# Perceiver block on one core: K products by block pairs, two projections on split operands, the first expert's rows by one-hot products

## The chip, the cores and the metric

The kernel runs as one program on 1 core of a Trainium2 chip. The metric is the device time of one execution in microseconds; before the change it is 798.98 us (median of 3 runs, 798.91 to 799.65).

## What is computed

The inputs are `x` (4 batches, 128 latent tokens, 512 features) and a context of 4 x 2048 x 512. Three residual steps follow each other, each on a layer norm of `x`, all in float32:

```python
x = x + xattn(_layernorm(x), ctx)   # 16 heads of 32; the softmax is over the 128 QUERIES (axis 1), for every key
x = x + attn(_layernorm(x))         # 16 heads, two groups of 64 tokens; the result's (h, t, d) axes are mixed by a reshape
x = x + ffn(_layernorm(x))          # 8 experts 512 -> 1024 -> 512, each token goes to its argmax expert only
```

In `xattn`, `k = ctx @ Wk + bk` and `v = ctx @ Wv + bv` are taken of all 4 x 2048 context rows, which is most of the work.

## The kernel before, in words

**Products on split operands.** A float32 product is made of two kinds. Where an operand pair was split into a rounded part (`..._hi`, type fp32r) and the rest (`..._lo`), a product is three fp32r matmuls: hi x hi, hi x lo, lo x hi. K and V of the context and the experts' second product work so; the others (Q, the local attention, the output projection, the experts' first product) are single float32 matmuls.

**The main loop.** `BLK` = 8 blocks of `SB` = 256 context rows per batch are 16 tiles `t` of 128 keys. TensorE's order is written out by hand in `batch(n, first)`: iteration `t` does `scores(n, t)` (K of tile t against all queries, into four banks), one piece of projection, and `weigh(n, t - 1)` (the weighted V of the tile before). The piece is `project_k(n, b)` at even `t` (block `b = t // 2 + 1`: 48 matmuls of 256 columns, line 991) and `project_v(n, b)` at odd `t` (24 matmuls of 512 columns, line 1005). So K of a block is made two iterations before the first scores that need it. Batches 1 to 3 start at `t = -3`, so that the end of one batch runs in the next one's order.

VectorE takes the maxima of a tile's scores (line 649), ScalarE makes the 16 exponentials (line 478), and `scores(n, t + 1)` waits until those of tile `t` have left the four banks. VectorE also moves K and V out of their banks (lines 631, 640). GpSimd scales V (line 386) and makes `ctx_lo` (line 371) after ScalarE's `ctx_hi` (line 488), two blocks ahead. Two buffers hold context blocks.

**Local work of the batch before.** In the iterations of batch n, `local(n - 1, place)` puts in the output projection (`AT_WO`, line 1103), layer norm, local Q and K, local scores and local V (`AT_S`, lines 1063 and 1070), and so on up to the router's logits. For the last batch the same runs alone in `local_last`, where TensorE fills waits with products of the identity (`idle_matmuls`).

**The experts.** Routing counts tokens per expert with small products. GpSimd scatters each token's row (`x_row`: normed row, residual row, factor, token number) to its slot in DRAM (line 430); slots that stay free were filled with blanks before (`blank_tile`, 32 DMAs on SP's queue, spread over all batches). Then SP loads a tile of slots for each expert (`load_slots`, line 307). TensorE runs `transpose_x(k)`, `down(k - 1)`, `up(k)` in turn for the 8 experts and one tile of overflow (k = 8), whose place is worked out on VectorE (the plan, lines 861 to 883) and read by SP with register loads. SP loads weights into three buffers: w1 of expert k when the hidden rows of k - 3 are split, w2 when the result of k - 3 is made. ScalarE's `split_w2(k + 1)` (line 545) stands ahead of `split_hidden(k)` (line 553) on its queue.

## Time and profile before

| | |
|---|---|
| median of 3 runs | 798.98 us |
| the profiled execution: its own time / its span | 794.61 / 792.9 us |
| mean granted TensorE clock (share of full) | 0.989 |
| TensorE, ScalarE, VectorE, GpSimd busy | 758.2, 453.3, 441.8, 176.1 us |
| moved by DMA | 94.26 MB, mean 119 GB/s |

The span goes from the first to the last instruction of one profiled execution; the execution's own time is a little more. A row of the chain is one piece of the work that ended last, with its start and length. A row of the timeline has the start, the length, engine, line, operation, result and operands, a count, and in brackets the idle time ahead of it with what ended it. A float32 matmul shows as two records (x32 for 16 matmuls). The share of busy time of TensorE says little, since its matmuls overlap; the chain tells how long a piece really held it.

### The profile page before, as it was taken

How to read it: one execution, taken by the hardware profiler on the slowest of the kernel's cores; microseconds unless marked ns; L12 is line 12 of the kernel's file. 1: busy time of each engine (PE TensorE's matmuls, PEld its weight loads, DVE VectorE, ACT ScalarE, POOL GpSimd, SP SyncE). 2: the span in 40 equal slices, each digit the busy share in tenths (PEclk: the TensorE clock that was granted, in tenths of full speed). 3: DMA queues.
4: the chain of work that ended last, by engine and by line, in shares of the span. 5: the costliest groups of instructions: out<-in, count | busy, mean ns of one | idle time of the engine just before them, and what ended most of it. 6: DMA issues, size and time to landing. Idle time of an engine off the chain costs nothing.

```text
span 792.9 us, 20708 instructions
## 1 busy us (share of the span) xinstructions
PE 758.2 (96%) x8396; PEld 660.4 (83%) x8396; DVE 441.8 (56%) x817; ACT 453.3 (57%) x2147; POOL 176.1 (22%) x143
## 2 busy tenths in 40 slices
PE   4999999999999999999999999999997869999996
PEld 4888888888788888797888879788886659999985
DVE  6456454555466454646655464665543354777774
ACT  1368667876468787656768774577765004243420
POOL 4023225222123233211332221223321020000000
PEclk9999999999999999999999999999999988999998
DMA  8171133011113301101333011122402986699930
GB/s 306 55 266 55 55 82 108 29 56 55 55 55 81 108 28 45 62 31 55 82 102 87 29 55 55 55 68 68 107 3 78 383 295 162 241 370 396 399 124 13
DMA packets 42160, 94.26 MB, mean 119 GB/s; under 512 B 13006, under 2 KB 13006, under 8 KB 42064
## 3 DMA queue, kind: packets, MB, share of 16 engines
q1 hardware_dynamic: 40768, 89.77, 33.8%
q0 software_dynamic: 1296, 3.15, 1.6%
q8 instruction: 67, 1.10, 0.6%
q14 instruction: 29, 0.24, 0.1%
HBM read 71.90 MB, written 22.32 MB: 119 GB/s over the span
## 4 chain that ended last, share of the span: by engine, by line
PE 88%; issue 5%; ACT 3%; DMA 2%; DVE 1%; POOL 1%; SPq 0%; POOLq 0%; ACTq 0%
PE ps_proj L991 23%; PE ps_proj L1005 22%; PE ps_s L1022 9%; PE ps_s L1241 8%; PE ps_pv L1049 8%; PE ps_pv L1255 6%; ACT e_sb L478 3%; PE ps_m L1120 3%; PE ps_m L967 2%; PE ps_m L1103 2%; PE ps_m L1070 1%; DMA slots<-x_row,slot_i 1%; DMA ctx_raw<-in_ctx_t 1%; PE ps_m L1140 1%; PE ps_m L1109 1%
## 5 line engine op out<-in xcount | busy, mean ns | idle before, releaser
L478 ACT ACTIVATE e_sb<-ps_s,nmax 128x128 f32<-128x128 f32 x1012 | 355.2, 404 | 174.7 <-DVE nmax L649 174.7
L478 ACT ACTIVATION_READ_ACCUMULATOR e_sb<-ps_s,nmax 128x1 f32 x1012 | 246.4, 244 | 0.0
L649 DVE TENSOR_REDUCE nmax<-ps_s 128x4 f32<-128x512 f32 x253 | 157.3, 686 | 71.1 <-PE ps_s L1022 71.1
L386 POOL TENSOR_TENSOR v_scaled<-v_raw,rz 128x512 f32<-128x512 f32 x64 | 68.0, 1062 | 432.7 <-issue 251.8
L991 PE MATMUL ps_proj<-ctx_hi,wk_hi 128*128 128x256 f32 x512 | 149.1, 291 | 4.9 <-POOL ctx_lo L371 4.9
L991 PE MATMUL ps_proj<-ctx_lo,wk_hi 128*128 128x256 f32 x512 | 145.9, 285 | 0.0
L991 PE MATMUL ps_proj<-ctx_hi,wk_lo 128*128 128x256 f32 x512 | 145.8, 285 | 0.0
L991 PEld LDWEIGHTS ps_proj<-ctx_hi,wk_hi 128*128 128x128 f32 x512 | 99.2, 194 | 8.4 <-POOL ctx_lo L371 5.3
L1005 PE MATMUL ps_proj<-wv_hi,ctx_hi 128*128 128x512 f32 x256 | 104.2, 407 | 0.0
L1005 PE MATMUL ps_proj<-wv_lo,ctx_hi 128*128 128x512 f32 x256 | 99.9, 390 | 0.0
L1005 PE MATMUL ps_proj<-wv_hi,ctx_lo 128*128 128x512 f32 x256 | 99.7, 390 | 0.0
L991 PEld LDWEIGHTS ps_proj<-ctx_lo,wk_hi 128*128 128x128 f32 x512 | 99.3, 194 | 0.0
L991 PEld LDWEIGHTS ps_proj<-ctx_hi,wk_lo 128*128 128x128 f32 x512 | 99.1, 194 | 0.0
L631 DVE TENSOR_TENSOR kt<-ps_proj,bk_col 128x512 f32<-128x512 f32 x64 | 43.9, 690 | 70.7 <-PE ps_proj L991 70.6
L371 POOL TENSOR_TENSOR ctx_lo<-ctx_raw,ctx_hi 128x1024 fp32r<-128x1024 f32 x32 | 77.5, 2422 | 7.6 <-ACT ctx_hi L488 7.6
L640 DVE TENSOR_TENSOR v_raw<-ps_proj,bv_row 128x512 f32<-128x512 f32 x64 | 44.0, 691 | 60.7 <-PE ps_proj L1005 60.5
L1022 PE MATMUL ps_s<-q_now,kt 32*128 32x128 f32 x2016 | 73.9, 282 | 1.4 <-ACT e_sb L478 1.0
L1022 PEld LDWEIGHTS ps_s<-q_now,kt 32*128 32x128 f32 x2016 | 62.5, 186 | 14.7 <-issue 13.7
L1049 PE MATMUL ps_pv<-e_sb,v_scaled 128*32 128x128 f32 x2048 | 69.2, 276 | 2.6 <-POOL v_scaled L386 2.6
L1241 PEld LDWEIGHTS ps_s<-xs_t,w 128*128 128x128 f32 x576 | 65.6, 192 | 1.7 <-DVE xs_t L888 1.0
L1049 PEld LDWEIGHTS ps_pv<-e_sb,v_scaled 128*32 128x32 f32 x2048 | 52.1, 109 | 18.0 <-issue 11.9
L1241 PE MATMUL ps_s<-xs_t,w 128*128 128x128 f32 x576 | 65.9, 275 | 0.8 <-DVE xs_t L888 0.8
(151 smaller groups left out, 872.8 us busy)
## 6 DMA issues: line engine op xcount, KB each, us to landing
w<-in_w SPq DMA_DIRECT2D x18, 2048.0 KB, 10.3
slots<-x_row SPq DMA_DIRECT2D x32, 513.0 KB, 6.6
ctx_raw<-in_ctx_t SPq DMA_DIRECT2D x32, 512.0 KB, 4.1
xs<-slots SPq DMA_DIRECT2D x9, 513.0 KB, 6.0
wqkv<-in_wqkv_t SPq DMA_DIRECT2D x1, 3072.0 KB, 14.6
b<-in_b SPq DMA_DIRECT2D x9, 256.0 KB, 11.7
wkv_raw<-in_wk SPq DMA_DIRECT2D x1, 1024.0 KB, 5.6
wq_sb<-in_wq SPq DMA_DIRECT2D x1, 1024.0 KB, 7.6
```

The source lines that it names most:

```text
L371: nc.gpsimd.tensor_tensor(out=ctx_lo[:, b % 2, :], in0=ctx_raw[:, b % 2, :], in1=ctx_hi[:, b % 2, :].bitcast(F32), op=ALU.subtract).then_i ...
L386: nc.gpsimd.tensor_tensor(out=v_scaled[:, t % 2, :].rearrange("p (h d) -> p h d", d=DH), in0=v_raw[:, t % 4, :].rearrange("p (h d) -> p h ...
L478: last = nc.scalar.activation(e_sb[:, t % 2, h * L:(h + 1) * L], banks[k][:, g, :], ACT.Exp, bias=nmax[:, t % 2, h:h + 1], scale=1.0, accu ...
L631: nc.vector.tensor_tensor(kt[:, b % 2, 2 * i:2 * i + 2, :], ps_proj[i][:, :].rearrange("p (m s) -> p m s", m=2), bk_col[:, 2 * i:2 * i + 2 ...
L640: nc.vector.tensor_tensor(v_raw[:, t % 4, :], ps_proj[t % 2][:, :], bv_row[:, :], ALU.add).then_inc(v_ready, 1)
L649: nc.vector.tensor_reduce(nmax[:, t % 2, :].rearrange("p (g k) -> p k g", k=G)[:, k, :], banks[k][:, :, :], AX, ALU.max, negate=True).then ...
L991: last = mm(ps_proj[i][:, m * SB:(m + 1) * SB], w[:, c, cols], z[:, b % 2, rows], start=k == 0, stop=k == 3 * C - 1, skip_group_check=True)
L1005: last = mm(ps_proj[i][:, :], z[:, b % 2, rows], w[:, c, :], start=k == 0, stop=k == 3 * C - 1)
L1022: last = mm(ps_s[k][:, g, :], kt[r, b % 2, g, rows], q_now[r, g, :], start=True, stop=True, skip_group_check=True)
L1049: last = mm(ps_pv[DH * k:DH * (k + 1), g, :], v_scaled[:, t % 2, h * DH:(h + 1) * DH], e_sb[:, t % 2, h * L:(h + 1) * L], start=t == 0 and ...
L1241: last = mm(ps_s[2 * banks + half][:, j, :], w1_sb[s][:, c, cols], xs_t[:, c, :], start=c == 0, stop=c == C - 1, skip_group_check=True)
L1255: last = mm(y_bank, h[:, j, :], w[:, j, :], start=j == i == 0, stop=j == J - 1 and i == 2)
```

## The change

- **K by pairs.** From pair 1 of batch 0 on, K is made for two blocks at once: `project_k(n, pair, half)` has 24 matmuls of 512 columns for half of the features. Of four iterations two are K and two are V. The second K half is in the iteration right ahead of the first scores that need it. `kt` holds two pairs; context blocks have four buffers (`RING`), and their splits are ordered three blocks ahead.
- **Split operands.** The output projection and the local V become three fp32r products each. The weights are split once, in batch 0 (VectorE `weight_high`, GpSimd `weight_low`); the activations each batch (ScalarE `attn_round`, `xn_round`; VectorE the rest). The output projection's first eight products need only ScalarE's part.
- **The first expert's rows.** TensorE makes them, already transposed, as products of the kept rows with one-hot columns (`gather`, `one_hot`), three batches' part before the last norm. `up(0)` no longer waits for the scatter and the slots' load. Expert 1's transposes are put into the middle of `down(0)`.
- **The plan** (`make_plan`) moves on VectorE from ahead of the first expert to behind its hidden rows, and SP reads it one turn later, ahead of the weights of k = 4.
- **The residual** stays in the slot row (`AT_HOME`): `x_sb` and `cur` go, `keep_rows` copies one half less. **Blanks** are all written in batches 1 to 3. The copy `q_now` goes; scores read `qf`.

```diff
+        def split_behind(n, t):
+            b = t // 2 + 3
+            if t % 2 or (b >= BLK and n == NB - 1):
+                return None
+            return (n, b) if b < BLK else (n + 1, b - BLK)
+        AT_HIGH, AT_LOW = (6, 7, 8, 9), (7, 8, 10, 11)
...
@@ SP @@
-            sp.wait_ge(plan_ready, 1)
-            n_over = sp.value_load(plan_i[0:1, 2 * OVER:2 * OVER + 1], min_val=0, max_val=OVER)
-            tile = sp.value_load(plan_i[0:1, OVER:OVER + 1], min_val=0, max_val=E * CAP - 1)
-            load_slots(3, tile, o_xs_in)
-            over_e = sp.value_load(plan_i[0:1, 0:1], min_val=0, max_val=E - 1)
             for k in range(3, E + 1):
+                if k == 4:
+                    sp.wait_ge(plan_ready, 1)
+                    n_over = sp.value_load(plan_i[0:1, 2 * OVER:2 * OVER + 1], min_val=0, max_val=OVER)
+                    tile = sp.value_load(plan_i[0:1, OVER:OVER + 1], min_val=0, max_val=E * CAP - 1)
+                    load_slots(3, tile, o_xs_in)
+                    over_e = sp.value_load(plan_i[0:1, 0:1], min_val=0, max_val=E - 1)
                 sp.wait_ge(ht_ready, 2 * (k - 2))
                 load_up(k % 3, e, up_in[k % 3])
                 sp.wait_ge(y_ready, k - 2)
                 load_down(k % 3, e, down_in[k % 3])
...
@@ GpSimd, batch @@
                     scale_v(n, t)
+                    if first == 0 and t in AT_LOW:
+                        weight_low(AT_LOW.index(t))
+                    split_low(*split_behind(n, t)) if split_behind(n, t) else None
...
@@ ScalarE, batch @@
                     exps(n, t)
+                    split_high(*split_behind(n, t)) if split_behind(n, t) else None
+                    if first < 0 and t == 0:
+                        attn_round(n - 1)
+                    if first < 0 and t == AT_X1 // 2 + 1:
+                        xn_round(n - 1)
...
@@ ScalarE, before the experts @@
             split_w2(0)
+            act.wait_ge(lg_ready, 3)
+            nc.scalar.activation(r_b[:, NB - 1, :], r_a[:, NB - 1, :], ACT.Exp).then_inc(lg_ready, 1)
+            split_hidden(0)
             act.wait_ge(scattered, NB * 16)
+            split_w2(1)
...
@@ VectorE @@
             def take_attn(n):
-                dve.wait_ge(pv_done, n * T + T)
-                nc.vector.tensor_copy(attn_t[:, :, :], ps_pv[:, :, :]).then_inc(attn_ready, 1)
+                dve.wait_ge(attn_high, n + 1)
+                nc.vector.tensor_tensor(attn_low[:, :, :], ps_pv[:, :, :], attn_hi[:, :, :].bitcast(F32), ALU.subtract
+                                        ).then_inc(attn_ready, 1)
...
+                if place == AT_K:
+                    dve.wait_ge(xn_high, n + 1)
+                    wait(dve, heads_out, n * 16)
+                    nc.vector.tensor_tensor(xn_low[:, :, :], xn_t[:, :, :], xn_hi[:, :, :].bitcast(F32), ALU.subtract
+                                            ).then_inc(xn_split, 1)
...
+            def one_hot(n):
+                return nc.vector.tensor_scalar(hot[:, n, :], iota_p[:, :], first_slot[:, n:n + 1], rank[:, n:n + 1],
+                                               ALU.subtract, ALU.is_equal)
...
@@ TensorE @@
+            def project_k(n, pair, half):
+                pe.wait_ge(ctx_split, n * BLK + 2 * pair + 2)
+                both = slice(2 * pair % RING, 2 * pair % RING + 2)
+                for i in range(2):
+                    if half:
+                        pe.wait_ge(k_ready, n * 2 * BLK + C * pair + i + 1)
+                    else:
+                        pe.wait_ge(v_ready, n * T + TPP * pair - 1 + i)
...
+                            last = mm(ps_proj[i][:, :].rearrange("p (b s) -> p b s", b=2), w[:, c, cols],
+                                      z[:, both, rows], start=k == 0, stop=k == 3 * C - 1)
...
+                pe.wait_ge(k_ready, 2 if n == 0 and t < TPB else n * 2 * BLK + C * (pair + 1))
...
+                    if n == t == 0:
+                        project_k_block(1)
+                    elif piece < 2:
+                        project_k(n, pair, piece)
+                    else:
+                        project_v(n, 2 * pair + piece - 2)
...
                 if place == AT_WO:
+                    pe.wait_ge(wo_split, 2)
+                    pe.wait_ge(attn_high, n + 1)
                     for g in range(G):
-                        last = mm(ps_m[:, :], attn_t[:, g, :], wo_sb[:, g, :], start=g == 0, stop=g == G - 1)
+                        for i, w in enumerate((wo_hi, wo_low)):
+                            mm(ps_m[:, :], attn_hi[:, g, :], w[:, g, :], start=g == i == 0, stop=False)
+                    pe.wait_ge(attn_ready, n + 1)
+                    for g in range(G):
+                        last = mm(ps_m[:, :], attn_low[:, g, :], wo_hi[:, g, :], start=False, stop=g == G - 1)
...
+            def gather(batches, ready):
+                pe.wait_ge(rows_kept, NB - 1)
+                pe.wait_ge(hot_ready, ready)
+                for n in batches:
+                    rows = xn if n == NB - 1 else x_row[:, n, :]
+                    for c in range(C):
+                        last = mm(ps_proj[1][:, c * P:(c + 1) * P], rows[:, c * P:(c + 1) * P], hot[:, n, :],
+                                  start=n == c == 0, stop=n == NB - 1, skip_group_check=True)
+                return last
...
-                if k < E:
+                if 1 < k < E:
                     transpose_x(k % 3, k, xs_in[k % 3], k // 3 * 16 + 16)
...
-                if k:
+                if k == 1:
+                    down(0, lambda: transpose_x(1, 1, xs_in[1], 16))
+                elif k:
                     down(k - 1)
```

**What moves on TensorE**, from the last norm to the first expert. Before (1109 transposes the normed rows, 1140 are the router's logits, 1189 the counts, 1169 products of the identity, 1230 transposes the slots' rows, 1241 is `up(0)`):

```order
L1109 MATMUL ps_m<-ident,xn 128x128 x4
L1140 MATMUL ps_m<-wr_sb,xn_t 128x8 x4
L1189 MATMUL ps_proj<-oh,before 128x8
L1189 MATMUL ps_proj<-oh,ones 128x8
L1169 MATMUL ps_pv<-ident 128x128 x42
L1230 MATMUL ps_m<-ident,xs_122 128x128 x4
L1241 MATMUL ps_s<-xs_t,w_0_104 128x128 x32
```

With the change (1233, 1264, 1318, 1298 and 1386 are the same steps, 1336 the one-hot products):

```order
L1336 MATMUL ps_proj<-hot,x_row 128x128 x12
L1298 MATMUL ps_pv<-ident 128x128 x6
L1233 MATMUL ps_m<-ident,xn 128x128 x4
L1298 MATMUL ps_pv<-ident 128x128 x2
L1264 MATMUL ps_m<-wr_sb,xn_t 128x8 x4
L1298 MATMUL ps_pv<-ident 128x128 x5
L1318 MATMUL ps_proj<-oh,before 128x8
L1318 MATMUL ps_proj<-oh,ones 128x8
L1298 MATMUL ps_pv<-ident 128x128 x3
L1336 MATMUL ps_proj<-hot,xn 128x128 x4
L1298 MATMUL ps_pv<-ident 128x128 x2
L1386 MATMUL ps_s<-xs_t,w_0_107 128x128 x32
```

The transposes of loaded slots ahead of `up(0)` are replaced by four one-hot products, and 42 products of the identity by 5 behind the counts.

**What moves on VectorE**, between the slots of the last batch and the hidden rows of the first expert. Before (879 to 883 end the plan, 911 is the rest of w2, 888 copies the expert's rows, 895 makes hidden rows):

```order
L879 TENSOR_SCALAR plan<-plan 128x1 x3
L881 COPY plan<-over_cum 128x1
L882 TENSOR_SCALAR plan<-plan 128x3
L883 CAST plan_i<-plan 128x7
L911 TENSOR_TENSOR w_low_110<-w_0_107,w_hi_113 128x2048 x2
L888 COPY xs_t<-ps_m 128x512
L895 TENSOR_SCALAR h_t<-ps_s,b_0_116 128x128 x4
```

With the change (884 makes the one-hot columns, 971 copies the rows, 994 is the rest of w2, 978 and 986 the hidden rows and their rest, 943 begins the plan):

```order
L880 TENSOR_TENSOR slot_i<-first_slot,rank 128x1
L884 TENSOR_SCALAR hot<-iota_p,first_slot,rank 128x128
L971 COPY xs_t<-ps_proj 128x512
L994 TENSOR_TENSOR w_low_113<-w_0_110,w_hi_116 128x2048 x2
L978 TENSOR_SCALAR h_t<-ps_s,b_0_122 128x128 x4
L986 TENSOR_TENSOR h_low<-h_t,h_hi 128x512
L978 TENSOR_SCALAR h_t<-ps_s,b_0_122 128x128 x4
L986 TENSOR_TENSOR h_low<-h_t,h_hi 128x512
L943 TENSOR_SCALAR over_cum<-ps_proj 128x8
```

The plan now stands behind the first expert's hidden rows and ahead of the copy of the second expert's.

**What moves on SP**, in the experts' loads. Before (307 loads slots, 323 to 326 read the plan into registers, 299 to 304 load weights of k = 3):

```order
L307 DMA xs_124<-slots 128x1026
L323 TENSOR_LOAD plan_i
L323 ISA x2
L324 TENSOR_LOAD plan_i
L324 ISA x2
L307 ISA
L307 DMA xs_125<-slots 128x1026
L326 TENSOR_LOAD plan_i
L326 ISA x2
L299 DMA w_0_104<-in_w 128x4x1024
```

With the change (334 loads slots, 352 to 355 read the plan, 326 to 331 load weights; `w_0` is k = 3, `w_1` is k = 4):

```order
L330 DMA w_0_110<-in_w 128x8x512
L331 DMA b_0_125<-in_b 128x512
L334 DMA xs_128<-slots 128x1026
L352 TENSOR_LOAD plan_i
L352 ISA x2
L353 TENSOR_LOAD plan_i
L353 ISA x2
L334 ISA
L334 DMA xs_131<-slots 128x1026
L355 TENSOR_LOAD plan_i
L355 ISA x2
L326 DMA w_1_108<-in_w 128x4x1024
```

The reads of the plan now stand between the loads for k = 3 and the first load for k = 4.

## Rows read from the trace of the kernel before

**Rows 1.** Page, part 1 (busy time of each engine) and the first line of part 4 (chain).

```profile
PE 758.2 (96%) x8396; PEld 660.4 (83%) x8396; DVE 441.8 (56%) x817; ACT 453.3 (57%) x2147; POOL 176.1 (22%) x143
...
PE 88%; issue 5%; ACT 3%; DMA 2%; DVE 1%; POOL 1%; SPq 0%; POOLq 0%; ACTq 0%
```

**Rows 2.** Chain that ended last, batch 2, two iterations: start us, us, what.

```profile
415.52 5.95 PE ps_proj L991 x48
...
423.58 5.66 PE ps_proj L1005 x24
...
430.26 0.03 issue
```

**Rows 3.** Timeline of all engines, one iteration: start us, us, engine, line, operation [idle before].

```profile
267.70 1.17 PE L1022 MATMUL ps_s<-q_now,kt 32*128 32x128 f32 x32
...
274.75 1.08 PE L1049 MATMUL ps_pv<-e_sb,v_scaled 128*32 128x128 f32 x32
...
274.85 0.69 DVE L631 TENSOR_TENSOR kt<-ps_proj,bk_col 128x512 f32<-128x512 f32 x1 [2.11 <-PE ps_proj L991]
...
275.14 0.29 ACT L478 ACTIVATION_READ_ACCUMULATOR e_sb<-ps_s,nmax 128x1 f32 x1
275.23 1.14 ACT L488 ACTIVATE ctx_hi<-ctx_raw 128x1024 fp32r<-128x1024 f32 x1
```

**Rows 4.** Chain, batch 1: output projection, local scores, local V.

```profile
178.09 3.63 PE ps_m L1103 x8
...
211.97 0.01 issue
...
212.88 3.63 PE ps_m L1070 x8
```

**Rows 5.** Groups of instructions by line and shape: count | busy, mean ns | idle before.

```profile
L507 ACT ACTIVATE xn_t<-ps_m 128x512 f32<-128x512 f32 x4 | 2.4, 597 | 12.5 <-PE ps_m L1109 12.5
...
L691 DVE TENSOR_TENSOR k2t<-ps_m,bqk_col 128x512 f32<-128x512 f32 x4 | 2.8, 692 | 16.2 <-PE ps_m L1120 16.2
...
L371 POOL TENSOR_TENSOR ctx_lo<-ctx_raw,ctx_hi 128x1024 fp32r<-128x1024 f32 x32 | 77.5, 2422 | 7.6 <-ACT ctx_hi L488 7.6
```

**Rows 6.** Batch 0, iterations 9 and 10: timeline of POOL, and the chain.

```profile
116.95 1.05 POOL L386 TENSOR_TENSOR v_scaled<-v_raw,rz 128x512 f32<-128x512 f32 x1 [10.68 <-issue]
...
120.80 1.17 PE ps_s L1022 x32
```

**Rows 7.** Timelines of DVE, POOL and PE before the first expert.

```profile
655.28 0.16 DVE L810 TENSOR_REDUCE rank<-oh_idx 128x1 f32<-128x8 f32 x1
...
658.38 0.17 DVE L883 CAST plan_i<-plan 128x7 int32<-128x7 f32 x1
...
656.42 0.97 POOL L430 DMA_INDIRECT slots<-x_row,slot_i  x1 [2.94 <-DVE slot_i L811]
...
668.29 3.95 PE L1241 MATMUL ps_s<-xs_t,w 128*128 128x128 f32 x33 [0.78 <-DVE xs_t L888]
```

**Rows 8.** Stretches of 2 us, PE: busy us (x), granted clock, DMA share, GB/s.

```profile
646.00:648.00 2.00, 0.00 (x0) 1.00 0.98 314
...
656.00:658.00 2.00, 2.00 (x11) 0.50 0.98 133
...
706.00:708.00 2.00, 2.00 (x11) 1.00 1.06 407
```

**Rows 9.** Timelines of SP's queue, DVE, PE and ACT in the expert stage.

```profile
663.19 3.19 SPq L307 DMA_DIRECT2D xs<-slots  x4
...
683.37 0.75 DVE L921 SCALAR_TENSOR_TENSOR y<-y,xs 128x512 f32<-128x512 f32 x1
...
692.53 0.75 SPq L299 DMA_DIRECT2D w<-in_w  x1
...
707.79 7.31 PE L1241 MATMUL ps_s<-xs_t,w 128*128 128x128 f32 x64
...
710.06 3.71 ACT L545 ACTIVATE w_hi<-w 128x2048 fp32r<-128x2048 f32 x2 [6.19 <-DMA b<-in_b]
```

More of the change, by code:

```diff
@@ L63, in program @@
         wv_lo = place("wv_lo", [P, C, D], F32R)
-        q_now = place("q_now", [P, G, L], F32)
         qf = place("qf", [P, G, NB * L], F32)
@@ L509, in batch @@
             def batch(n, first):
-                if first < 0:
-                    split_high(n, 0)
                 for t in range(first, AFTER):
@@ L523, in _ @@
             split_high(0, 1)
+            split_high(0, 2)
             batch(0, 0)
@@ L670, in local @@
             def local(n, place, last=False):
-                row = cur[:, :]
+                row = home(n)
                 if place == AT_WO:
@@ L838, in route_first @@
                 slot(idle)
+                dve.wait_ge(iota_ready, 1)
+                for n in range(some):
+                    last = one_hot(n)
+                last.then_inc(hot_ready, 1)
             local_last(NB - 1)
@@ L1021, in scores @@
                         r = slice(DH * k, DH * (k + 1))
-                        last = mm(ps_s[k][:, g, :], kt[r, b % 2, g, rows], q_now[r, g, :], start=True, stop=True,
+                        last = mm(ps_s[k][:, g, :], kt[r, pair % 2, g, rows], qf[r, g, queries], start=True, stop=True,
                                   skip_group_check=True)
@@ L1034, in last_scores @@
                         r = slice(DH * k, DH * (k + 1))
-                        last = mm(ps_last[k][:, g, :], kt[r, (BLK - 1) % 2, g, rows], q_now[r, g, :], start=True,
-                                  stop=True, skip_group_check=True)
+                        last = mm(ps_last[k][:, g, :], kt[r, (PAIRS - 1) % 2, g, rows],
+                                  qf[r, g, (NB - 1) * L:NB * L], start=True, stop=True, skip_group_check=True)
                 return last
@@ L1214, in local_last @@
                 route_first()
-                idle_matmuls(18, pv_idle)
-                for place in (AT_X2, AT_LG):
-                    local(n, place)
+                idle_matmuls(5, pv_idle)
+                gather(range(n), 1)
+                idle_matmuls(6, pv_idle)
+                local(n, AT_X2)
+                idle_matmuls(2, pv_idle)
+                local(n, AT_LG)
+                idle_matmuls(5, pv_idle)
             local_last(NB - 1)
@@ L1245, in _, with down @@
             y_bank = ps_pv[:, :, :].rearrange("p g l -> p (g l)")
-            def down(k):
+            def down(k, between=None):
                 wait(pe, y_ready, k)
                 for j in range(J):
+                    if j == J // 2 and between is not None:
+                        between()
                     if j % 4 == 0:
```

292 lines of the change are left out of this document (175 added, 117 removed).

## The prediction

> **What bounds the kernel now.** I read the page's shares first, then the chain by stages, then the timelines of each engine where the change cuts. TensorE is busy 96% of the span and makes 88% of the chain [rows 1], so the time falls if its pieces get shorter, as long as no wait fills the hole. In the main loop the reader should see two kinds of iteration: one with 48 narrow K products, 5.95 us, and one with 24 wide V products, 5.66 us; the second ends with an idle of 0.03 us [rows 2]. That small idle matters. Scores of the next tile wait for the exponentials: they start at 267.70, the last exponential ends at 275.14 + 0.29 = 275.43 [rows 3], 7.73 us later, and with the signals the loop is some 7.8 us. A V iteration is 1.1 (scores, 1.17 at most) + 5.66 + 1.0 (weighted V, from 429.24 to the idle at 430.26) = 7.8 us. TensorE and ScalarE are in balance there; a K iteration is 0.3 us longer and has that much to give, not more. Behind the loop a serial stretch ends in the experts, where the chain waits for slots written to DRAM and read back [rows 7], and where in the second half the DMA engines are full, share 1.06 at 407 GB/s [rows 8].
>
> All durations are of the profiled execution, 794.61 us; the median of the runs is 798.98, and I carry differences over unscaled.
>
> **1. K by pairs.** 15 pairs change (4 + 4 + 4, and 3 in batch 0). A pair cost 2 x 5.95 = 11.90 us and becomes 48 products as wide as V's, 2 x 5.66 = 11.32 [rows 2]: 0.58 us less, 8.7 in all. The 30 iterations now meet the loop of the exponentials as V's do; at a third of the 0.03 idle each that is 0.3 back: **-8.4**. The rows show 124 ns for a product of 256 columns and 236 for one of 512, so doubling the width saves 12 ns per pair of products. The Trainium skill ("TensorE: Matmul & The Clock Gate", Back-to-back issue gap) gives columns / 2.4 + 2.5 ns; by it merging saves only 2.5 ns, on 720 products 1.8 us, and the whole change would come out 6.6 us slower than forecast. The trace does not agree with it for these operands, 124 against 109 ns.
>
> The second half of K is now moved out of its banks right ahead of its first scores. That takes VectorE 0.69 us, beginning 0.10 us after the weighted V that covers it for 1.08 [rows 3], so about 0.3 us are spare: nothing, and if VectorE were late by more, each us costs 1 us at 16 pair borders. Moving from two to four context buffers makes loads earlier; nothing waits for them.
>
> **2. Output projection in the loop**, three times. 3.63 us [rows 4] becomes 12 products of 236 ns = 2.83. But its first operand now comes from ScalarE, which has exponentials (ending 7.7 us after the scores' start), 1.14 of `split_high` [rows 3] and 0.60 for the rounding (by the row of a move of the same tile [rows 5]): ready at 9.5, while TensorE is there at 8.95. Gain 0.8 - 0.6 = 0.2 each: **-0.6**. VectorE, which waits for the same rounding, starts the next maxima 1.2 us late; 8.5 us and more of other products stand before the next scores and cover it.
>
> **3. Local V in the loop**, three times. 3.63 becomes 2.83. VectorE gets one more operation of 0.69 us [rows 5] ahead of the maxima, of which 0.3 lie behind the scores' start; the local scores started just when the exponentials ended, idle 0.01 [rows 4], so that 0.3 is lost: **-1.5**.
>
> **4. Weights split in batch 0.** GpSimd's `weight_low` is of the size of `ctx_lo`, 2.42 us [rows 5]. At iteration 8 both stand behind `scale_v`, which ends at 118.00; the second would end at 118.00 + 2 x 2.42 = 122.84. K of the pair can start behind the scores, 120.80 + 1.17 = 121.97 [rows 6]: **+0.9**. The other three, and the copies on VectorE, lie beside 7.8 us of products; the removed `q_now`, `keep_rows` half and blanks lay beside work too.
>
> **5. `local_last`.** The same two projections: the rounding (0.60) takes the place of the copy (0.69), 3.63 to 2.83, so -0.9; local V alone -0.5, as its second half waits for the exponentials: **-1.4**.
>
> **6. The first expert's start.** Before: the rank starts at 655.28, the scatter is issued at 656.42, `up(0)` starts at 668.29 [rows 7]: 13.0 us. Now behind the rank: the slot and the one-hot columns (2 small operations, 0.4 us), four products of 128 x 128, the copy of the rows (0.69), `up(0)`. The four products are the unknown: the 32 products of this size in an `up` take 7.31 us [rows 9], so four are 0.91; at the lower of the two clocks (granted 0.50, 1.2 GHz, at 656 to 658 [rows 8]) twice that, and the products of the identity put ahead of them also double. Gain between 9 and 10.9 us, and up to 12.6 if the denser order also keeps the clock up through the logits and counts ahead (before, TensorE did nothing at 646 to 648 and the clock then fell [rows 8]; now 6 products of the identity and 12 one-hot ones stand closer to the norm). I take **-11.0**, between the ends, because half of that idle is filled.
>
> **7. What the experts give back.** U is the start of `up(0)`. The plan, some 2.9 us from 655.6 to 658.55 [rows 7], now stands on VectorE behind expert 0's hidden rows. The copy of expert 1's rows waits for it (0.7 us late for TensorE), and w2's rest, the result of expert 0 and the hidden rows of expert 1 come later; I count 1.6 us on TensorE, between 0 and 3.9 (all of the plan and another us). The result of expert 0, made at U + 15.8 before (683.37 + 0.75 [rows 9]), comes at about U + 19.7. SP waits for it, for its store and the load of a tile, as before, and then reads the plan and loads the overflow tile: before, the row of four tile loads took 3.19 us [rows 9], of which the plan's reads and the fourth load are about 2.0, and a last read of 0.8 follows. So the first weights of expert 4, issued at 692.53 = U + 24.2 [rows 9], go out at U + 30.9. Their pair landed 17.5 us later (710.06), 2.3 us behind the start of `up(3)` at 707.79 [rows 9]; that was not waited for by TensorE, so I take 2.6 as the limit, since ScalarE splits w2 ahead of the hidden rows. Now `up(3)` is at U + 41.1, limit U + 43.7. Landing: 5.0 MB (w1, w2 and the overflow tile) at 407 GB/s [rows 8] are 12.3 us, 13.7 with the issue; 17.5 if it goes as before. So U + 44.6 to 48.4, a stall of 0.9 to 4.7. I take 2.2, nearer the short end, since less shares the engines by then. The Trainium skill ("DMA: Bandwidth & Descriptors", Anatomy of one DMA) gives 2.0 us + bytes / 436 GB/s; by it, an estimate, the landing is U + 44.4 and the stall 0.7. From there DMA is full to the last weights, TensorE's 13.2 us per expert ((707.79 - 668.29) / 3 [rows 7, 9]) follow it, and the delay stays. Together **+3.8**.
>
> Sum: -8.4 - 0.6 - 1.5 + 0.9 - 1.4 - 11.0 + 3.8 = -18.2. 794.61 becomes 776.4, and the median **780.8 us**.
>
> **Rivals.**
> A, *the weights take the first expert's gain back.* All of step 7's upper bounds (1.6 + 4.7) and step 6 at the half clock, 9.5: the sum is -18.2 + 2.5 + 1.5 = -14.2, 784.8 us. For it: DMA share above 1 for most of the experts' stage; against: less lies in the queue at U + 31.
> B, *nothing is given back.* Loss 1.6, start 12.6 us earlier: -18.2 - 2.2 - 1.6 = -22.0, 777.0 us. For it: the clock's fall at 648 came after an idle that is now partly filled.
> C, *a wide K product costs as much as two narrow ones,* because its moving operand lies in two stretches where V's is one: step 1 gives nothing, -9.8, 789.2 us. For it: K and V differ in that operand, so the 124 and 236 ns need not be the width's alone; against: at 256 columns K is already within 5% of half a V product. The rule of the page named in step 1 would put this at 787.4.
> D, *a new wait at each pair border, slower than before.* Place: the scores behind K's second half; price: 16 times the time by which VectorE's move misses the weighted V. Slower by over 0.2% (1.6 us, about what a measurement of this kernel can tell) from 19.8 / 16 = 1.24 us each, near 802 us at 1.3. Against: 0.3 us are spare and VectorE is busy 56% [rows 1].
> E, *the gather does not free the start*, because expert 0's result or expert 1's rows still wait for the scatter: step 6 and 7 cancel, -11.0, 788.0 us. Against: `up(0)` and `down(0)` last 13.2 us, longer than scatter and load.
>
> **Chances.** Forecast (its own range 778 to 784) 0.50, A 0.17, B 0.15, C 0.05, D 0.04, E 0.06, something unseen 0.03. All but D and the unseen are faster by over 0.2%; of the unseen I put 0.02 to no change and 0.01 to slower: 0.93 faster, 0.02 same, 0.05 slower. The range takes in the forecast, A, B and most of C and E: 773 to 789.
>
> **What would show it.** Right: K and V pieces both 5.66 us in the chain, no new idle ahead of scores; the output projection in the loop with an idle of 0.6 us that ends with ScalarE; one wait of TensorE for `ctx_lo` of about 0.9 in batch 0; `up(0)` some 2.5 us behind the rank; ScalarE's split of expert 4's w2 waiting for a DMA and TensorE idle 1 to 5 us around `down(3)`. Wrong: K pieces above 5.8; idles ahead of the scores at every fourth iteration that end with VectorE; the clock at half in `up(0)`; the experts' period above 13.3 us throughout, which would mean DMA sets it.

## The result, and the profile after

The changed kernel takes 790.03 us (median of 4 runs, 787.8 to 790.8) against 798.94 of the kernel before; the ratio of runs on the same chip is 0.9879, 95% interval 0.9866 to 0.9891, which is 9.7 us less. The forecast was 18.2 us less, and the range, 773 to 789, missed it by one. The profiled execution took 789.49 us, only 5.1 less than the profiled one of before; the rest lies in that one execution of before, as the last of the experiments shows.

Part 1 of the page and the first line of part 4 answer to [rows 1]: TensorE has 734 records less and 13 us less busy time. The shares of this chain add up to 87% only, since it can be followed back no further than to 99.54 us. TensorE's 71% are four fifths of that part, and 81% of the span in the run with the norm away from the border below, whose chain goes back to the start: less than the 88% before, so others hold more of the path.

```profile
PE 745.2 (95%) x7662; PEld 623.7 (79%) x7662; DVE 451.6 (57%) x825; ACT 456.3 (58%) x2155; POOL 183.5 (23%) x145
...
PE 71%; DVE 4%; DMA 4%; ACT 4%; issue 3%; POOL 1%; SPq 0%; POOLq 0%; ACTq 0%; DVEq 0%
```

Where the two profiles part is read at five marks of TensorE, each in both traces, in us:

| mark | before | after | difference | since the mark above | forecast since the mark above |
|---|---|---|---|---|---|
| output projection of batch 0 | 178.02 | 181.22 | +3.2 | +3.2 | -0.8 |
| last weighted V of the main loop | 607.79 | 603.80 | -4.0 | -7.2 | -8.8 |
| rank of the last rows | 655.28 | 651.34 | -3.9 | +0.1 | -1.4 |
| `up(0)` | 668.29 | 655.08 | -13.2 | -9.3 | -11.0 |
| `up(4)` | 720.92 | 715.77 | -5.2 | +8.1 | +3.8 |

**The main loop.** In the chain of batch 2 (start us, us, what) a K piece of 24 wide products (line 1100) takes what a V piece (line 1119) takes, as forecast from [rows 2]. But the scores behind it now take 1.17 and not 1.10, since TensorE is there a little ahead of the exponentials.

```profile
237.35 5.67 PE ps_proj L1100 x24
243.03 1.01 PE ps_pv L1164 x32
244.04 0.01 issue
244.04 1.17 PE ps_s L1137 x32
245.22 5.66 PE ps_proj L1100 x24
...
253.06 5.68 PE ps_proj L1119 x24
```

**Batch 0.** One pair border waits. These are rows of the timelines of GpSimd, VectorE and TensorE in iterations 7 to 10 (in brackets the idle ahead and what ended it). Read from the top: `ctx_lo` stands ahead of the root (line 391) on GpSimd; VectorE waits for the root, then makes the normed rows, and only then moves K's second half (line 687); TensorE waits 2.06 us for that. Further down it waits 1.18 us for a `ctx_lo`, with a weight's low half ahead of it on GpSimd.

```profile
96.64 2.39 POOL L399 TENSOR_TENSOR ctx_lo<-ctx_raw,ctx_hi 128x1024 fp32r<-128x1024 f32 x1
98.98 0.55 POOL L391 TENSOR_TENSOR rstd<-var_eps,power 128x1 f32<-128x1 f32 x1
...
99.57 0.55 DVE L634 TENSOR_SCALAR xn<-x_row,mv,rstd 128x512 f32<-128x512 f32 x1 [2.87 <-POOL rstd L391]
100.03 1.40 DVE L687 TENSOR_SCALAR kt<-ps_proj,bk_col 128x512 f32<-128x512 f32 x2
...
101.53 2.09 PE L1137 MATMUL ps_s<-qf,kt 32*128 32x128 f32 x32 [2.06 <-DVE kt L687]
103.56 1.11 PE L1049 MATMUL ps_m<-ident,xn 128*128 128x128 f32 x4
...
125.71 0.50 PE L1100 MATMUL ps_proj<-ctx_hi,wk_hi 128*128 128x512 f32 x1 [1.18 <-POOL ctx_lo L399]
```

The stretches of 2 us (length, busy us and count of PE, PEld, DVE, ACT and POOL, granted clock, DMA share, GB/s) show why the scores take 2.09 and the transposes 1.11: behind the idle TensorE was granted the lower of its two clocks, 1.2 instead of 2.4 GHz.

```profile
100.00:102.00 2.00, 0.47 (x8) 0.50 (x12) 2.00 (x4) 0.00 (x0) 0.00 (x0) 0.86 0.00 0
102.00:104.00 2.00, 2.00 (x34) 1.78 (x30) 0.35 (x2) 0.00 (x0) 0.00 (x0) 0.50 0.00 0
```

**The experts.** The chain from the rank on answers to [rows 7] and [rows 9]. The last scatter took 10.46 us (6.76 before) and the tile load 5.07. So expert 1's rows arrive while half of `down(0)` is still undone; TensorE, idle for 3.2 us, does their transposes in 1.12 and that half (line 1402, x12) in 3.71, the first of it at the lower clock (granted 0.51 and 0.64 in the two stretches from 668 to 672).

```profile
651.34 0.17 DVE rank L879
...
652.48 10.46 DMA slots<-x_row,slot_i
...
663.32 5.07 DMA xs<-slots
668.40 0.04 issue
668.44 1.12 PE ps_m L1375 x4
669.56 3.71 PE ps_pv L1402 x12
673.27 7.16 PE ps_s L1386 x64
...
688.43 0.76 DVE y L1004
...
689.63 15.38 DMA b<-in_b
705.01 0.02 issue
705.04 3.71 ACT w_hi L593 x2
```

The last rows are the second stall: ScalarE splits expert 4's w2 when it has landed, at 705.04, and `down(3)` waits 2.87 us for that (first row below). SP's queue shows why it is late: w2 of expert 3 (line 330) goes out at 676.10, then SP is held till 684.66 by the store of the first expert's result, then come the plan and the two tile loads, and w1 of expert 4 at 687.54. Its w2 goes out at 689.21, as soon as the second expert's result (line 1004 in the chain) is made.

```profile
710.14 0.47 PE L1402 MATMUL ps_pv<-w_hi,h_hi 128*128 128x512 f32 x1 [2.87 <-DVE h_low L986]
...
665.14 0.38 SPq L326 DMA_DIRECT2D w<-in_w  x1
...
676.10 0.38 SPq L330 DMA_DIRECT2D w<-in_w  x1
...
684.66 2.26 SPq L334 DMA_DIRECT2D xs<-slots  x2
687.54 0.38 SPq L326 DMA_DIRECT2D w<-in_w  x1
...
689.21 0.38 SPq L330 DMA_DIRECT2D w<-in_w  x1
```

Of the 8.1 us given back, 4.8 come at `up(1)`, which starts 18.02 us behind `up(0)` (13.23 before), and 3.1 at `up(4)`, 16.24 behind `up(3)` (13.13 before). From `up(4)` on both kernels go at 13.13 us an expert to the end.

### The profile page after: what moved, and what is told of

It reads as the page before. It is cut to its first block, busy times and chain, and to the rows that moved or that the text cites. A ratio compares the mean times of both kernels' runs of the same rounds, so it can differ in the third digit from the quotient of the medians.

```text
span 787.7 us, 19263 instructions
## 1 busy us (share of the span) xinstructions
PE 745.2 (95%) x7662; PEld 623.7 (79%) x7662; DVE 451.6 (57%) x825; ACT 456.3 (58%) x2155; POOL 183.5 (23%) x145
## 4 chain that ended last, share of the span: by engine, by line
PE 71%; DVE 4%; DMA 4%; ACT 4%; issue 3%; POOL 1%; SPq 0%; POOLq 0%; ACTq 0%; DVEq 0%
PE ps_proj L1100 19%; PE ps_proj L1119 18%; PE ps_s L1137 8%; PE ps_pv L1164 7%; PE ps_s L1386 5%; PE ps_pv L1402 5%; PE ps_m L1244 4%; ACT e_sb L515 3%; DMA b<-in_b 2%; DMA slots<-x_row,slot_i 1%; PE ps_m L1224 1%; DVE s L768 1%; PE ps_m L1233 1%; DVE nm L767 1%; DMA xs<-slots 1%
## 5 line engine op out<-in xcount | busy, mean ns | idle before, releaser
L1100 PE MATMUL ps_proj<-ctx_hi,wk_hi 128*128 128x512 f32 x240 | 96.9, 404 | 1.2 <-POOL ctx_lo L399 1.2
L1100 PE MATMUL ps_proj<-ctx_lo,wk_hi 128*128 128x512 f32 x240 | 93.7, 390 | 0.0
L1100 PE MATMUL ps_proj<-ctx_hi,wk_lo 128*128 128x512 f32 x240 | 93.7, 390 | 0.0
L687 DVE TENSOR_SCALAR kt<-ps_proj,bk_col 128x512 f32<-128x512 f32 x60 | 45.0, 751 | 66.0 <-PE ps_proj L1100 65.9
L1137 PE MATMUL ps_s<-qf,kt 32*128 32x128 f32 x2016 | 74.9, 285 | 4.9 <-DVE kt L687 2.1
L1137 PEld LDWEIGHTS ps_s<-qf,kt 32*128 32x128 f32 x2016 | 63.9, 188 | 17.7 <-issue 16.7
L1386 PEld LDWEIGHTS ps_s<-xs_t,w 128*128 128x128 f32 x576 | 65.6, 192 | 1.1 <-DVE xs_t L971 0.4
L593 ACT ACTIVATE w_hi<-w 128x2048 fp32r<-128x2048 f32 x18 | 33.4, 1902 | 42.6 <-DMA b<-in_b 33.3
L1119 PEld LDWEIGHTS ps_proj<-wv_hi,ctx_hi 128*128 128x128 f32 x256 | 48.2, 188 | 11.9
L1119 PEld LDWEIGHTS ps_proj<-wv_hi,ctx_lo 128*128 128x128 f32 x256 | 48.1, 188 | 10.4
```

The lines of the kernel that those rows point to most:

```text
L687: nc.vector.tensor_scalar(kt[:, pair % 2, m, :], ps_proj[i][:, :], bk_col[:, m:m + 1], None, ALU.add).then_inc(k_ready, 1)
L1100: last = mm(ps_proj[i][:, :].rearrange("p (b s) -> p b s", b=2), w[:, c, cols], z[:, both, rows], start=k == 0, stop=k == 3 * C - 1)
L1119: last = mm(ps_proj[i][:, :], z[:, b % RING, rows], w[:, c, :], start=k == 0, stop=k == 3 * C - 1)
L1137: last = mm(ps_s[k][:, g, :], kt[r, pair % 2, g, rows], qf[r, g, queries], start=True, stop=True, skip_group_check=True)
L1386: last = mm(ps_s[2 * banks + half][:, j, :], w1_sb[s][:, c, cols], xs_t[:, c, :], start=c == 0, stop=c == C - 1, skip_group_check=True)
```

## The experiments

Each run is compared with the kernel before on its own chip by the ratio of times. A difference to the changed kernel is the difference of the ratios times 798.9; ratios are known to 0.12 to 0.28%, so such a difference to some 2 us, and where it is smaller I go by the trace. A single trace has a spread of its own: in the seven whose batch 0 is that of the changed kernel, batch 0's output projection starts between 179.5 and 184.0 us.

| run | ratio (interval) | against the changed kernel, us |
|---|---|---|
| norm away from the border | 0.9839 (0.9820 to 0.9858) | -3.2 |
| context split first | 0.9853 (0.9834 to 0.9873) | -2.1 |
| expert 1's transposes behind | 0.9884 (0.9862 to 0.9905) | +0.4 |
| plan one turn later | 0.9853 (0.9835 to 0.9872) | -2.1 |
| scatters early | 0.9966 (0.9944 to 0.9989) | +7.0 |
| idle filled | 0.9863 (0.9835 to 0.9891) | -1.3 |
| transposes behind, result first | 0.9829 (0.9810 to 0.9849) | -4.0 |
| narrow K | 0.9952 (0.9936 to 0.9968) | +5.8 |
| all mended steps | 0.9776 (0.9755 to 0.9796) | -8.2 |
| expert 0's rows by slots | 0.9964 (0.9943 to 0.9984) | +6.8 |
| all mended steps, narrow K | 0.9854 (0.9837 to 0.9871) | -2.0 |
| kernel before again | 0.9999 (0.9985 to 1.0012) | |

**Batch 0: the norm.**

```diff
-        AT_NORM = {2: 1, 8: 2, 14: 3}
+        AT_NORM = {2: 1, 8: 2, 12: 3}
```

> The fourth batch's norm moves from place 14 to place 12 of batch 0, so it no longer stands on VectorE ahead of the move of K's second half at a pair border. My theory: in the changed kernel that move waited for the norm, the norm for GpSimd's root, and the root for a ctx_lo of 2.4 us; TensorE was idle for 2.06 us, its clock fell to 0.5, the scores took 2.09 instead of 1.10 and the transposes 1.04 instead of 0.59. All of it goes: the stretch 100 to 116 is granted 1.00 again, no wait of TensorE for the move of K, 3.5 us less than the 790.0 of the changed kernel, 786.5. Rival: the border itself is late, whatever stands ahead of it; then the wait stays (other borders should show it too) and the time is 790.0.

785.88 us, -3.2. No scores of TensorE wait for the move of K any more, the clock of 100 to 116 us is 1.00, and batch 0's output projection starts at 177.93 instead of 181.22. The two moves of the second half are now done as each bank is ready (rows of VectorE's timeline):

```profile
96.62 0.75 DVE L687 TENSOR_SCALAR kt<-ps_proj,bk_col 128x512 f32<-128x512 f32 x1 [0.20 <-PE ps_proj L1100]
99.27 0.75 DVE L687 TENSOR_SCALAR kt<-ps_proj,bk_col 128x512 f32<-128x512 f32 x1 [1.90 <-PE ps_proj L1100]
```

So the border itself costs nothing, as forecast; what stood ahead of the move on its engine did. The wait for `ctx_lo` further down is still there, with 0.74 us instead of 1.18:

```profile
122.07 0.51 PE L1100 MATMUL ps_proj<-ctx_hi,wk_hi 128*128 128x512 f32 x1 [0.74 <-POOL ctx_lo L399]
```

**Batch 0: the order on GpSimd.**

```diff
-                    if first == 0 and t in AT_LOW:
-                        weight_low(AT_LOW.index(t))
                     split_low(*split_behind(n, t)) if split_behind(n, t) else None
+                    if first == 0 and t in AT_LOW:
+                        weight_low(AT_LOW.index(t))
```

> On GpSimd in batch 0 the split of the next context block goes ahead of the half of a weight's low part, instead of behind it. My theory: K near 124 us waited 1.2 us for ctx_lo only because a weight's low half of 2.4 us stood ahead of it; the wait goes, 1.2 to 1.7 us less than 790.0, 788.5. Rival: ctx_lo is late because ScalarE rounds ctx_hi only behind its exponentials; then the wait stays and nothing changes, 790.0.

787.57 us, -2.1, and the wait for `ctx_lo` near 124 us is gone. The time alone would not settle 1.2 us. Nor is 1.2 all that the wait can cost: in four of the seven traces that have it unchanged the clock fell to 0.50 around it, and the K piece behind took 7.32 to 7.36 us instead of 5.74 (first row, from the run with the transposes behind). In the profile of the run itself the border still idled for 2.05 us, but the clock behind it stayed at 1.00 and the scores took 1.17: the same idle does not always cost the clock (second row).

```profile
126.51 7.32 PE ps_proj L1100 x24
...
102.00:104.00 2.00, 2.00 (x36) 1.75 (x29) 1.27 (x3) 0.41 (x3) 0.00 (x0) 1.00 0.00 0
```

**Expert 1's transposes behind `down(0)`.**

```diff
-                if k == 1:
-                    down(0, lambda: transpose_x(1, 1, xs_in[1], 16))
-                elif k:
+                if k:
                     down(k - 1)
+                if k == 1:
+                    transpose_x(1, 1, xs_in[1], 16)
```

> The transposes of expert 1's rows go from the middle of the first expert's down products to behind them. My theory: those rows land 13.3 us after the first up begins, whatever TensorE does, and in the changed kernel TensorE waited 3.2 us for them with half of the down products still undone, lost its clock and did that half at 0.5. Now the half lies in the wait: the second up starts 14.8 us after the first instead of 18.2, 3.4 us earlier. If the weights of expert 4 follow that (they are asked for behind the second expert's result), all of it stays: 786.6. Rival: these weights are bound by the rate of the DMA engines; then the stall at the fourth down grows by what was gained, and the time is 789 to 790.

790.28 us, +0.4. `up(1)` starts 14.55 us behind `up(0)` (18.02 in the changed kernel), but from `up(3)` to `up(4)` it is now 21.00 us (16.24): the gain is given back, and more. So the wait for expert 1's rows was not what bounds the end. The rival's outcome came; its cause, the DMA rate, was still open.

**The plan one turn later.** `if k == 4:` ahead of SP's plan reads becomes `if k == 5:`.

> SyncE reads the plan and loads the overflow tile ahead of expert 5's weights instead of expert 4's. Theory of the prediction (its step 7): the reads and the tile put off the first weights of expert 4 by 2.9 us, and with them the stall of about 3 us at the fourth down: w1 of expert 4 goes out at 684.7 instead of 687.5 and 2 to 3 us are gained, 787.5. Rival: its w2 is what TensorE waits for, and that is issued behind the second expert's result, at 689.2, whatever the plan does; then the landing moves by less than 1 us: 789 to 790.

788.35 us, -2.1. With U for the start of `up(0)`, w1 of expert 4 goes out at U + 28.1 (32.5 in the changed kernel), w2 at U + 31.0 (34.1), and ScalarE has it at U + 47.4 (50.0). Not all of that is the edit, since expert 1's rows also came sooner here. In the four runs whose experts are those of the changed kernel (norm apart, split first, idle filled, narrow K) w1 goes out at U + 30.7 to 31.7, and ScalarE has w2 at U + 47.8 to 48.9. Against them the plan's place moves w1 by 2.6 us or more, as the theory has it, but the landing by as little as 0.4. That is the rival: w2 goes out right behind the second expert's result (made at 688.72, sent at 688.75). That the plan is worth 2 us is not shown; the profiled execution took 791.13, more than that of the changed kernel.

**The scatters early.** The first three go ahead of the last root on GpSimd.

```diff
-            inverse_root(3 * NB - 1)
...
             for n in range(NB - 1):
                 scatter_rows(n)
+            inverse_root(3 * NB - 1)
             keep_rows(NB - 1)
```

> GpSimd issues the scatters of the first three batches as soon as their slots are known (near 637 us) instead of behind the last root (644). Theory: the last batch's scatter takes 8 to 10.5 us because it shares its queue with the three others and with the weights; alone it lands in 5 to 6 us, expert 1's rows come 4 us earlier, and the wait in the middle of the first down goes. How much of it stays depends on expert 4's weights, which the run of the transposes behind the down products showed to absorb such a gain: but here the first expert's result, behind which they are asked for, comes 4 us earlier too. 4 us less than 790.0, 786. Rival: the three scatters now meet the DRAM trip of the last local heads (638 to 641), which is on the path, and take back 1 to 3 us: 787 to 789. Second rival: the gain is absorbed anyway, 790.

794.96 us, +7.0: the first rival, at more than twice its price. In the chain the last scatter, alone now, takes 4.48 us; but the load of the local heads, which had taken 2.8 us, takes 9.42 beside three scatters.

```profile
636.93 9.42 DMA mixed<-local_heads
...
657.54 4.48 DMA slots<-x_row,slot_i
...
662.41 7.41 DMA xs<-slots
```

**The idle filled.** `idle_matmuls(6, pv_idle)` ahead of the last norm's transposes becomes `idle_matmuls(25, pv_idle)`.

> 19 more products of the identity stand ahead of the last norm's transposes, where TensorE was idle for 2.4 us and came out with a granted clock of 0.50. Theory: the clock stays at 1.0 from 642 to 654; transposes 1.12 to 0.67, logits 1.71 to 0.9, the last count and the one-hot products each to half. The rank comes 1.3 us earlier and the first up 2.3 us; since expert 1's rows and the weights of expert 4 hang on the rank and not on the first up, 1.3 of it stays: 788.7. Rival: the filler makes the transposes late by as much as it gains, or the clock falls all the same: 790.0.

786.75 us, -1.3 with an interval that holds 0. In the trace the transposes take 0.54 instead of 1.12 and the rank comes 11.50 us after the load of the local heads is issued (12.89 in the changed kernel), 1.4 less. It is not more because the chain now goes through ScalarE's split of w2, 3.70 us, which stands ahead of the router's last exponential.

**The first expert's result first.** Beside the edit of the transposes:

```diff
                 if k:
-                    if k <= E:
+                    if 1 < k <= E:
                         low_w2(k)
...
                     take_y((k - 1) % 3, (k - 1) % 3 if k <= E else 3, (k - 1) % 2, k - 1, down_in[(k - 1) % 3],
                            (k - 1) // 3 * 32 + 32, (k - 1) // 2 * 16)
+                    if k == 1:
+                        low_w2(1)
```

> Beside the transposes behind the down products (as in the run of them alone) VectorE makes the first expert's result ahead of the low half of expert 1's w2 instead of behind it. Theory: expert 4's weights are late because a chain hangs on the first expert's result: its store, the tile load that waits for the store, the plan, and only then w1 and w2 of expert 4; and w2 of expert 3 hangs on it directly. The result was made at U + 20.3 (U: start of the first up); now at U + 15.5. w2 of expert 3 goes out at U + 16 instead of U + 20.3, w1 of expert 4 at U + 27 to 28 instead of U + 32.5, and lands some 17 us later: the stall at the fourth down, 7.9 us in the run of the transposes alone, falls to 0.5 to 2.5. 5 to 6 us less than 790.0, 784.5. Rival: the rate of the DMA engines bounds the landing; then it moves by under 1 us, and the time is 789 to 790.

784.06 us, -4.0. VectorE makes the result at U + 15.3 (670.00 - 654.74) and the low half behind it:

```profile
670.00 0.75 DVE L1004 SCALAR_TENSOR_TENSOR y<-y,xs 128x512 f32<-128x512 f32 x1
670.67 4.49 DVE L994 TENSOR_TENSOR w_low<-w,w_hi 128x2048 fp32r<-128x2048 f32 x2
```

SP sends w2 of expert 3 at U + 16.0 (U + 21.0 in the changed kernel) and w1 of expert 4 at U + 27.1. Expert 4's w2 goes out at U + 31.1, as in the run with the plan later, but ScalarE has it at U + 44.4 instead of 47.4: what differs is when the loads ahead of it were asked for. `up(4)` starts 13.40 us behind `up(3)` instead of 21.00. Some 1.6 us of the gain go again at `up(5)`, 14.70 behind `up(4)`. So the stall hung on the order of the requests, and not on the DMA rate alone.

**Narrow K.** `project_k` makes its two blocks one after the other:

```diff
+                    for d in range(2):
...
-                            last = mm(ps_proj[i][:, :].rearrange("p (b s) -> p b s", b=2), w[:, c, cols],
-                                      z[:, both, rows], start=k == 0, stop=k == 3 * C - 1)
+                                last = mm(ps_proj[i][:, d * SB:(d + 1) * SB], w[:, c, cols],
+                                          z[:, 2 * pair % RING + d, rows], start=k == 0, stop=k == 3 * C - 1,
+                                          skip_group_check=True)
```

> The pairs of context blocks stay, in the same order and buffers, but K of a pair is made of 48 products of 256 columns again instead of 24 of 512. Theory of the prediction (its step 1): a product costs 124 ns at 256 columns and 236 at 512, so each of the 30 iterations of K takes 5.95 instead of 5.66 us, and as TensorE is in balance with the exponentials there, all of it shows: 8.4 to 8.7 us more than 790.0, 798.5. Rival one (the issue gap of 2.5 ns a product): 1.8 us more, 791.8. Rival two: the exponentials set the loop of the changed kernel, so that only part of the 0.29 shows, 3 to 5 us more: 793 to 795.

794.20 us, +5.8 by the ratio, between the forecast and its second rival. The chain has a K iteration of 247.36 - 239.30 = 8.06 us against 7.87 (245.22 - 237.35) with wide products: 0.19 and not 0.29, as the scores grow from 1.10 to 1.17 and 0.02 is idle.

```profile
239.30 5.95 PE ps_proj L1101 x48
245.25 1.01 PE ps_pv L1166 x32
246.26 1.10 PE ps_s L1139 x32
247.36 5.94 PE ps_proj L1101 x48
```

A batch takes 145.84 us from output projection to output projection; 144.21 with wide K; 146.64 before. So 1.6 of the 2.4 us a batch are K's width and 0.8 the rest, which I put down to the split operands; no run takes these out alone.

**All mended steps together**, with the plan at `k == E`:

> The changed kernel with the mended steps together: the norm apart from the pair border, the context split ahead of the weights' low halves, the idle ahead of the last norm filled, expert 1's transposes behind the down products, the first expert's result ahead of w2's low half, and the plan read only ahead of the overflow tile's own weights. If the mechanisms are separate, as my theory has it, the gains add: 3.2 (norm) + 1.2 (split) + 1.3 (idle) + 4.0 (result) + about 1 (plan, since expert 5's weights were still late in the run of the result) = 10.7 less than 790.0: 779.3. Rival: the experts' stage is bound by the DMA rate from the last scatter on and takes back what is gained ahead of it; then 783 to 785.

778.78 us, 0.9776 of before. By the ratio 8.2 of the 10.7 expected are there, by the medians 11.3. The 10.7 counts batch 0 too high: its output projection starts at 177.86, and with the norm's edit alone it started at 177.93, so the split first adds nothing to that (`ctx_lo` is not waited for, but the scores two iterations on wait 1.12 us for exponentials). The stall at the fourth expert is gone (`up` starts are 13.13 to 13.14 apart from `up(2)` to `up(7)`), the clock is 1.00 from 642 to 652, and `up(0)` comes 2.7 us behind the rank. It beats both kernels.

**Expert 0's rows by the slots again**, all else of the change kept (`gather` and its one-hot columns out; the plan, the transposes and ScalarE's split of w2 where they stood):

> The changed kernel without the gather: expert 0's rows come from the slots in DRAM again, the plan stands where it stood before, the rest of the change stays. It tells what the prediction's steps 6 and 7 come to together. Forecast of these steps: 7.2 of gain, so 797.2 without it. Theory now: the first up starts 9.3 us later than with the gather, and 8.1 come back by the fourth up, so the net gain is 1.2 against a scatter of 6.8 us: 791.2; but if the last scatter takes 8 to 10 us here as in every profile of the changed kernel, the first up is later by so much and the gather is worth 3 to 5: 793 to 795. Rival: without the gather nothing is lost at all, 790 or below.

794.71 us, +6.8 by the ratio, where the prediction's steps 6 and 7 came to 7.2. The traces show less. From the rank to `up(4)` it is 720.32 - 654.05 = 66.3 us here and 715.77 - 651.34 = 64.4 in the changed kernel; of the 4.6 us between these two profiled executions 2.4 arise in batch 0, where the edit changes nothing. Over all traces that way takes 61.2 to 64.4 us in the five kernels with the changed kernel's experts, and 65.6 to 70.7 in the three executions without the gather. So it gains, but whether 2 us or 7 is not settled.

```profile
654.05 0.17 DVE rank L879
...
720.32 7.31 PE L1373 MATMUL ps_s<-xs_t,w 128*128 128x128 f32 x64
```

**All mended steps, narrow K.** The edit of the narrow K on that kernel.

> The kernel with all mended steps (778.8), K of a pair again in 48 narrow products. There no pair border waits and nothing follows a late clock, so it prices the width of K alone. The prediction's step 1: 8.4, so 787.2. Theory now: the traces of the narrow K and of the wide one have a K iteration of 8.06 against 7.88, since with wide products TensorE reaches the scores ahead of the exponentials and waits; 30 times 0.18 to 0.20 is 5.4 to 6.1: 784.5. Rival: once the other waits are gone the loop is bound by the exponentials everywhere, and the width is worth under 3: 781.

786.65 us, 0.9854: 6.2 more by the ratios. The main loop ends 5.1 us later in the trace (last output projection at 607.76 instead of 602.67). That is the theory's size; 8.4 is at the edge of what the interval leaves.

**The kernel before again.**

> The kernel before once more, unchanged, for a second profile of it. Its first profiled execution took 794.6 where its other runs take 797 to 800. If the last scatter of 6.8 us (against 8.1 to 10.5 in the changed kernel) is a matter of that one execution, it takes 8 us or more here and the profiled time is nearer 798; if the change makes the scatter longer, it takes 6.8 again.

The profiled execution took 798.16 us, 3.6 more than the first one. Its last scatter took 9.09 us, and its first `up` 9.49 instead of 7.41, at the lower clock (rows of the chain, and one of the stretches).

```profile
653.78 0.17 DVE rank L810
...
654.91 9.09 DMA slots<-x_row,slot_i
```

```profile
670.00:672.00 2.00, 2.00 (x10) 2.00 (x11) 0.00 (x0) 0.00 (x0) 0.00 (x0) 0.50 0.71 289
```

From rank to `up(1)` it is 685.07 - 653.78 = 31.3 us, against 681.52 - 655.28 = 26.2 in the first profile: more than the whole difference of the two. The profile on which the prediction worked had a short scatter and a full clock just there, and a scatter of 9 us needs no change.

## Why the prediction was wrong

The sign was right; the sum was 18.2, and 9.7 came. The step that failed is step 1, which put the pair border at nothing; beside it step 1's width and step 5's gain were put too high, and step 7's loss too low.

- **Step 1, the pair border ("nothing") failed first.** About 0.3 us was indeed spare at the borders, but only where VectorE reaches the move in time. At one of them the norm of batch 0 stood ahead, waiting for GpSimd. The step looked at the move's length and its cover, not at what is queued ahead of it. The run with the norm apart measures 3.2. Without it the time would have been some 787, inside the range. It is rival D's mechanism, at one place instead of sixteen.
- **Step 1, the width, was too large.** Forecast 8.4, measured 5.8 and 6.2, some 0.7 of it. The piece is 5.66 as said; but the loop of the exponentials, taken as 7.8 us, is 7.87, so that 0.10 of 0.29 is lost at each of 30 iterations, where the step took a hundredth. Rival C did not come. The Trainium skill ("TensorE: Matmul & The Clock Gate", Back-to-back issue gap) gives columns / 2.4 + 2.5 ns for an isolated matmul, and says that a stream of weight loads and matmuls is spaced otherwise; the estimate of 1.8 us for the width took it for the stream. The two runs of narrow K do not agree with that estimate.
- **Steps 2 and 3** are 0.8 us a batch in the trace (146.64 to 145.84 with K narrow), 0.7 forecast. **Step 4** forecast 0.9, and the wait is 1.18, or some 2.8 where the clock falls with it.
- **Step 5** (1.4) gave nothing up to the rank: 0.1 lost. The output projection did shrink, 2.08 + 0.93 in place of 3.69, and the store of the local heads was issued 5.0 us earlier (633.14, 638.17 before). From there to the last norm (643.84, 648.14 before) 0.7 went, and from the norm to the rank another 0.4.
- **Steps 6 and 7 are wrong in their parts.** The first `up` came 9.3 earlier and not 11.0: the clock was at 0.50 from 646 to 654, the lower end of step 6's range. It starts 3.74 us behind the rank, and 2.67 in the run with the idle filled, at full clock. The give-back was 8.1 and not 3.8 in these two profiles: 4.8 and not 1.6 at `up(1)`, 3.1 and not 2.2 at `up(4)`. Rival A took 1.6 for the upper bound at `up(1)`, where step 7 itself gives 3.9. That the sum of 7.2 lies near the 6.8 by ratio may be luck, as the traces do not bear it out.
- **The stall of step 7.** The stall of expert 4's weights was forecast in its place, but put down to the plan, which was to make the first expert's result late on VectorE (U + 19.7) and to hold SP's queue. VectorE was done with the plan at 667.92 and idle for 1.68 us behind it. The result, made at U + 21.0, stood behind expert 1's rows and the low half of w2, and the run with the result first shows that this order is the larger part: SP asked for what follows some 5 us late. The Trainium skill ("DMA: Bandwidth & Descriptors", Anatomy of one DMA) gives its formula for DMAs on GpSimd's path, while these loads go out on SP's queue; the estimate from it put the landing at U + 44.4 us. The trace does not agree: it was U + 50.0.
- **Rival E**: expert 1's rows did wait for the scatter, 3.2 us and the clock. Taking that wait away alone gained nothing, as the next one took it.

Width 6.0, split operands 2.4 and gather 6.8, less 3.2 for the border (the 1.2 of `ctx_lo` does not add to it), come to 12.0; 9.7 was measured. Each of these terms is uncertain by some 2 us, the gather's most. Something else is lost in batch 0: with all steps mended and K narrow its output projection starts at 178.82, against 178.02 and 177.23 in the two profiles of before, and no run here shows by what. That the last scatter is long because it shares the way with the three others is shown by the run with the last scatter alone (4.48 us); why it differs between executions of one kernel, 6.8 and 9.1 us, is open.

## What to carry to other kernels

When a move gets a new deadline, list what stands ahead of it on its engine at every place where it occurs, and what that in turn waits for; a mean of one iteration does not show the one place with a norm. When a start is brought forward, follow the first result to whoever asks for the next loads behind it: an early start with a late result gives the gain back. Do not add the gains of two waits that follow each other on one path: with the first one gone, the second may be hidden, or another may take its place. And take a second profile of the kernel before, where the stretch to be cut holds a transfer: here one execution's scatter and clock were worth 5 us.

## What was not expected of the hardware

The granted clock behind the same idle of TensorE at the same place was 0.50 in one execution and 1.00 in another: behind the wait of 2.05 to 2.07 us at the pair border it fell in five of eight traces, and around the shorter wait of 1.16 to 1.18 us for `ctx_lo` in four of seven. Row scatters hold the DMA engines at little use: from 652 to 654 us, when only the scatters' queue moved anything, they are full by share (1.11) at 92 GB/s, against 407 GB/s of weights at share 1.06 [rows 8], and a load that needed 2.8 us took 9.4 beside three of them.

```profile
652.00:654.00 2.00, 2.00 (x11) 2.00 (x11) 0.00 (x0) 0.00 (x0) 0.97 (x1) 0.50 1.11 92
```
